# Near chunks of an attention kernel: four instead of two taken from copied scores, with the row top added by ScalarE

### What is the reference?

```python
def _cope(q, sim, pos_emb):
    G = sigmoid(sim)
    P = flip(cumsum(flip(G, -1), -1), -1)
    P = minimum(P, T_MAX - 1)                 # T_MAX = 64
    E = einsum('bnc,ct->bnt', q, pos_emb)
    w = P - floor(P)
    return w * take(E, ceil(P)) + (1 - w) * take(E, floor(P))
# x: (4, 1024, 256), 16 heads of 64
sim = einsum('bid,bjd->bij', q, k) * scale
sim = sim + _cope(q, sim, pos_emb)
attn = softmax(sim, axis=-1)
out = einsum('bij,bjd->bid', attn, v)
```

### Which lines change?

The copied scores grow from 256 to 512 keys per tile (`ZW`), so that four of the eight chunks are near and four far. The near chunks lose the product that subtracts the row's top: ScalarE adds the negated top (`shift`) to the copied scores in place, in four instructions at the head of the slot in which they are used, and TensorE then only transposes. `nf`, the row for the far chunks, and the output buffer `oraw` become single. ScalarE's order moves: the rounding behind exp 4, exp 5 ahead of projection 1 and the table, the output copy right behind exp 8, the gates behind exp 9. VectorE makes `shift` and `nf` in two instructions, and `nf`'s low part after one other instruction.

```diff
-    NB, W, ZW, WP = 4, WINDOW, 256, WINDOW + 1
+    NB, W, ZW, WP = 4, WINDOW, 512, WINDOW + 1
...
     def pe_logits(pe, g, s, c):
...
-            pe.matmul(bank[:, 0:IW], m.onesR[:, :], m.rb[:, :], start=True, stop=False)
+            if c == FCH:
+                pe.wait_ge(z_shifted, g + 1)
             for t in range(NB):
-                last = pe.matmul(bank[:, t * 128:(t + 1) * 128], zs[s % 4][:, t, (c - FCH) * 128:(c - FCH + 1) * 128],
-                                 ident[:, :], is_transpose=True, start=False, stop=(t == NB - 1))
+                last = pe.transpose(bank[:, t * 128:(t + 1) * 128], zs[s % 4][:, t, (c - FCH) * 128:(c - FCH + 1) * 128],
+                                    ident[:, :])
...
+    def act_shift(act, g, s, tiles):
+
+        act.wait_ge(row_top, g + 1)
+        for t in tiles:
+            last = act.activation(zs[s % 4][:, t, :], zs[s % 4][:, t, :], ACT.Identity, bias=m.shift[:, t:t + 1])
+        if NB - 1 in tiles:
+            last.then_inc(z_shifted, 1)
...
     def dve_row_top(dve, g, s):
-        ge(dve, row_mm, g - 1)
-        dve.tensor_tensor(nf[:, :, 0], m.top[:, :], m.zmax[:, :], ALU.max).then_inc(nf_hi, 1)
-        dve.tensor_tensor(m.top[:, :], m.top[:, :], m.zmax[:, :], ALU.max).then_inc(row_top, 1)
+        ge(dve, z_shifted, g)
+        ge(dve, row_mm, g)
+        dve.scalar_tensor_tensor(m.shift[:, :], m.zmax[:, :], -1.0, m.top[:, :], ALU.mult, ALU.min).then_inc(row_top, 1)
+        dve.scalar_tensor_tensor(m.nf[:, :, 0], m.zmax[:, :], -1.0, m.top[:, :], ALU.mult, ALU.min).then_inc(nf_hi, 1)
+
+    def dve_row_low(dve, g):
+
+        dve.wait_ge(row_top, g + 1)
         dve.wait_ge(nf_hi, g + 1)
-        dve.wait_ge(row_top, g + 1)
-        dve.tensor_tensor(nf[:, :, 32], m.top[:, :], nf[:, :, 0].bitcast(FP32), ALU.subtract).then_inc(nf_ready, 1)
+        dve.tensor_tensor(m.nf[:, :, 32], m.shift[:, :], m.nf[:, :, 0].bitcast(FP32), ALU.subtract).then_inc(nf_ready, 1)
...
     @blk.scalar
             exp(2)
+            if back:
+                act_shift(act, *back, (0, 1))
             project(0)
             exp(3)
+            if back:
+                act_shift(act, *back, (2, 3))
             scores(0)
+            exp(4)
             if mid:
                 act_round(act, mid[0])
-            exp(4)
             scores(1)
             if mid:
                 act_bytes(act, mid[0])
+            exp(5)
             project(1)
             if mid:
                 act_table(act, *mid)
-            exp(5)
             exp(6)
             scores(2)
             exp(7)
             if after:
                 act_row(act, after[0])
             scores(3)
+            exp(8)
+            if back:
+                act_out(act, *back)
+            project(2)
+            exp(9)
             if front:
                 act_gates(act, *front)
-            exp(8)
-            project(2)
-            if back:
-                act_out(act, *back)
-            exp(9)
```

More of the change, by code:

```diff
@@ L231, in near_attention @@
     far_top, row_top, nf_hi, nf_ready = sem("far_top"), sem("row_top"), sem("nf_hi"), sem("nf_ready")
+    z_shifted = sem("z_shifted")
     row_mm, row_set = sem("row_mm"), sem("row_set")
     logits_ready, exp_done, pv_done, O_copied = sem("logits_ready"), sem("exp_done"), sem("pv_done"), sem("O_copied")
-    stored = [sem("stored_even"), sem("stored_odd")]
+    stored = sem("stored")
     loaded, tokens = [sem("loaded_even"), sem("loaded_odd")], sem("tokens")
@@ L344, in pe_row @@
         for t in range(NB):
-            last = pe.matmul(m.pM[:, t * 128:(t + 1) * 128], m.nf[s % 2][:, t, :], m.identR[:, :], start=True, stop=True)
+            last = pe.matmul(m.pM[:, t * 128:(t + 1) * 128], m.nf[:, t, :], m.identR[:, :], start=True, stop=True)
         last.then_inc(row_mm, 1)
@@ L445, in act_out @@
         act.wait_ge(pv_done, (g + 1) * CHUNKS)
-        ge(act, stored[s % 2], 32 * (g // 2))
-        act.activation(m.oraw[s % 2][:, 0:IW], m.pO[0:DH + 1, 0:IW], ACT.Copy).then_inc(O_copied, 1)
+        ge(act, stored, 32 * g)
+        act.activation(m.oraw[:, 0:IW], m.pO[0:DH + 1, 0:IW], ACT.Copy).then_inc(O_copied, 1)
     def pool_fractions(gp, g, t):
@@ L484, in dve_top @@
             dve.wait_ge(S_ready, g * NB + t + 1)
-            dve.reduce_max(m.fmax[s % 2][:, t:t + 1], sl[:, 0:512], AX)
+            dve.reduce_max(m.fmax[s % 2][:, t:t + 1], sl[:, 0:512], AX, negate=True)
         if 1 in halves:
             dve.wait_ge(S_read, g * NB + t + 1)
-            dve.reduce_max(m.fmax[s % 2][:, NB + t:NB + t + 1], sl[:, 512:FAR], AX).then_inc(S_max, 1)
+            dve.reduce_max(m.fmax[s % 2][:, NB + t:NB + t + 1], sl[:, 512:FAR], AX, negate=True).then_inc(S_max, 1)
     def dve_guard(dve, g):
@@ L524, in dve_far_top @@
         ge(dve, nf_ready, g)
-        dve.tensor_tensor(m.top[:, :], fmax[:, 0:NB], fmax[:, NB:2 * NB], ALU.max).then_inc(far_top, 1)
+        dve.tensor_tensor(m.top[:, :], fmax[:, 0:NB], fmax[:, NB:2 * NB], ALU.min).then_inc(far_top, 1)
     def dve_products(dve, g):
@@ L553, in dve_row_top @@
     def dve_row_top(dve, g, s):
-        nf = m.nf[s % 2]
         dve.wait_ge(logits_summed, g + 1)
         dve.wait_ge(far_top, g + 1)
-        ge(dve, row_mm, g - 1)
-        dve.tensor_tensor(nf[:, :, 0], m.top[:, :], m.zmax[:, :], ALU.max).then_inc(nf_hi, 1)
-        dve.tensor_tensor(m.top[:, :], m.top[:, :], m.zmax[:, :], ALU.max).then_inc(row_top, 1)
+        ge(dve, z_shifted, g)
[4 more added lines that the diff above has]
+        dve.wait_ge(row_top, g + 1)
         dve.wait_ge(nf_hi, g + 1)
-        dve.wait_ge(row_top, g + 1)
-        dve.tensor_tensor(nf[:, :, 32], m.top[:, :], nf[:, :, 0].bitcast(FP32), ALU.subtract).then_inc(nf_ready, 1)
+        dve.tensor_tensor(m.nf[:, :, 32], m.shift[:, :], m.nf[:, :, 0].bitcast(FP32), ALU.subtract).then_inc(nf_ready, 1)
     def sp_store(sp, n, g, s):
@@ L569, in sp_store @@
         sp.dma_start(attnT_d[bass.ds(n, 1), h, :, part * IW:(part + 1) * IW].rearrange("a d n -> (a d) n"),
-                     m.oraw[s % 2][0:DH, 0:IW]).then_inc(stored[s % 2], 16)
+                     m.oraw[0:DH, 0:IW]).then_inc(stored, 16)
         sp.dma_start(sums_d[bass.ds(n, 1), h, part * IW:(part + 1) * IW],
-                     m.oraw[s % 2][DH:DH + 1, 0:IW]).then_inc(stored[s % 2], 16)
+                     m.oraw[DH:DH + 1, 0:IW]).then_inc(stored, 16)
     def run(eng, slot):
@@ L729, in slot @@
                 dve_covered(dve, mid[0])
+            if before:
+                dve_row_low(dve, before[0])
+            if mid:
                 dve_far_top(dve, *mid)
@@ L778, in _ @@
         sp_store(sp, PAIRS - 1, G - 1, (G - 1) % UB)
-        for par in range(2):
-            sp.wait_ge(stored[par], 32 * G // 2)
+        sp.wait_ge(stored, 32 * G)
 class NearBuffers:
@@ L801, in __init__ @@
         self.identR, self.onesR = sb("identR", [128, 128], F32R), sb("onesR", [128, 128], F32R)
-        self.nf, self.rb = two("nf", [128, 4, 128], F32R), sb("rb", [128, 512], F32R)
+        self.nf, self.rb = sb("nf", [128, 4, 128], F32R), sb("rb", [128, 512], F32R)
         self.cap, self.C, self.U = sb("cap", [128, 4 * WP]), sb("C", [128, 4 * WP]), sb("U", [128, 4 * WP])
@@ L807, in __init__ @@
         self.high_bits, self.low_bits = sb("high_bits", [128, 4 * W], I32), sb("low_bits", [128, 4 * W], I32)
-        self.zs = [sb(f"zs{i}", [128, N]) for i in range(4)]
+        self.zs = [sb(f"zs{i}", [128, 4 * 512]) for i in range(4)]
         self.fmax, self.top, self.zmax = two("fmax", [128, 8]), sb("top", [128, 4]), sb("zmax", [128, 4])
+        self.shift = sb("shift", [128, 4])
         self.pr = [sb(f"pr{i}", [128, 512]) for i in range(RING)]
-        self.oraw = two("oraw", [DH + 1, 512])
+        self.oraw = sb("oraw", [DH + 1, 512])
         self.pS, self.pT = [pb(f"pS{i}", N) for i in range(2)], [pb(f"pT{i}") for i in range(2)]
@@ L883, in _ @@
             link(dve.tensor_copy(m.identR[:, :], consts["ident"][:, :]))
-            link(dve.tensor_scalar(m.onesR[:, :], consts["ident"][:, :], 0.0, -1.0, ALU.mult, ALU.add))
-            link(dve.tensor_scalar(m.nf[0][:, :, :], consts["ident"][:, :].unsqueeze(1).broadcast_to([128, 4, 128]), 0.0, None, ALU.mult))
-            link(dve.tensor_copy(m.nf[1][:, :, :], m.nf[0][:, :, :].bitcast(FP32)))
+            link(dve.tensor_scalar(m.onesR[:, :], consts["ident"][:, :], 0.0, 1.0, ALU.mult, ALU.add))
+            link(dve.tensor_scalar(m.nf[:, :, :], consts["ident"][:, :].unsqueeze(1).broadcast_to([128, 4, 128]), 0.0, None, ALU.mult))
             for p in range(2):
```

### What did one profiled run look like?

The page is one execution under the profiler, slowest core; times in us unless marked ns, Lnnn a source line. Parts: engine busy times, 40 slices in busy tenths (PEclk is TensorE's granted clock), DMA queues, the critical chain, the costliest instruction groups (busy, mean ns, idle before and its releaser), DMA issues. The chain is left out here.

```text
span 3159.7 us, 46650 instructions
## 1 busy us (share of the span) xinstructions
PE 2983.8 (94%) x11698; PEld 1822.9 (58%) x11698; DVE 2756.8 (87%) x5565; ACT 1779.1 (56%) x3734; POOL 684.8 (22%) x1160
## 2 busy tenths in 40 slices
PE   4599999999999999999999999999999998599998
PEld 4356666666666666656665666666666665355554
DVE  5499999999999999999999999999999999266666
ACT  2366666666666666666666666666666665133332
POOL 0022221222222222222222222222222222133332
PEclk8799999999999999999999999999999999799999
DMA  3322222222222222222222222222222220244442
GB/s 127 103 57 52 52 53 52 52 66 53 53 52 53 53 53 53 66 54 53 53 53 52 53 53 62 50 52 53 52 52 53 52 47 7 55 107 108 105 110 61
DMA packets 183265, 193.20 MB, mean 61 GB/s; under 512 B 20696, under 2 KB 123232, under 8 KB 181984
## 3 DMA queue, kind: packets, MB, share of 16 engines
q1 hardware_dynamic: 181472, 186.12, 24.5%
q0 software_dynamic: 1536, 4.20, 0.3%
HBM read 63.89 MB, written 25.69 MB: 28 GB/s over the span
## 5 line engine op out<-in xcount | busy, mean ns | idle before, releaser
L372 PE MATMUL n_pO<-n_pr,n_va 128*65 128x512 f32 x2048 | 1054.6, 596 | 35.8 <-ACT n_pr L442 21.5
L442 ACT ACTIVATE n_pr<-n_pT 128x512 f32<-128x512 f32 x1024 | 598.1, 596 | 433.9 <-PE n_pT L358 307.1
L354 PE MATMUL n_pT<-n_qs,n_ks 128*128 128x512 f32 x1536 | 776.9, 587 | 0.0
L457 POOL TENSOR_TENSOR n_wX<-n_T,n_C 128x184 f32<-128x184 f32 x512 | 281.2, 549 | 1829.8 <-DVE n_T L495 1402.0
L335 PE MATMUL n_pS<-n_ks,n_qs 128*128 128x512 f32 x2048 | 595.1, 413 | 27.2 <-DVE n_fmax L488 14.7
L354 PEld LDWEIGHTS n_pT<-n_qs,n_ks 128*128 128x128 f32 x1536 | 288.8, 190 | 391.3 <-issue 386.0
L512 DVE COPY_PREDICATED n_X<-n_low_bits,n_X 128x720 f32<-128x720 uint8 (+2 forms) x384 | 414.0, 1078 | 18.6
L335 PEld LDWEIGHTS n_pS<-n_ks,n_qs 128*128 128x128 f32 x2048 | 362.8, 190 | 108.3 <-issue 48.5
L372 PEld LDWEIGHTS n_pO<-n_pr,n_va 128*65 128x65 f32 x2048 | 263.0, 136 | 257.7 <-issue 87.6
L512 DVE COPY_PREDICATED n_X<-n_high_bits,n_X 128x608 f32<-128x608 uint8 (+2 forms) x384 | 369.2, 962 | 7.1 <-ACT n_X L410 4.1
L485 DVE TENSOR_REDUCE n_fmax<-n_pS 128x1 f32<-128x512 f32 x512 | 347.7, 679 | 23.6 <-PE n_pS L335 23.5
(11 more groups left out here) (135 smaller groups left out, 3802.7 us busy)
## 6 DMA issues: line engine op xcount, KB each, us to landing
n_ks<-n_hi SPq DMA_DIRECT2D x256, 128.0 KB, 2.4
n_ks<-n_lo SPq DMA_DIRECT2D x256, 128.0 KB, 2.4
n_qs<-n_hi SPq DMA_DIRECT2D x128, 128.0 KB, 2.3
n_qs<-n_lo SPq DMA_DIRECT2D x128, 128.0 KB, 2.4
attnT_scratch<-n_oraw SPq DMA_DIRECT2D x128, 128.0 KB
aT<-attnT_scratch SPq DMA_DIRECT2D x32, 512.0 KB, 4.6
rc<-recip_scratch SPq DMA_DIRECT2D x64, 256.0 KB, 8.8
n_wd<-in_L_attn_Wkv_dram SPq DMA_DIRECT2D x64, 128.0 KB, 2.4
```

Source lines behind the costliest of these rows:

```text
L354: pe.matmul(bank[:, 0:IW], ks[:, c * 128:(c + 1) * 128], m.qs[pp][h][:, part * IW:(part + 1) * IW], start=(j == 0), stop=False)
L372: pe.matmul(m.pO[0:DH + 1, 0:IW], m.va[pp][:, c, h, :], m.pr[c % RING][:, 0:IW], start=(c == 0), stop=(c == CHUNKS - 1)).then_inc(pv_done, 1)
L442: act.activation(m.pr[c % RING][:, 0:IW], m.pT[c % 2][:, 0:IW], ACT.Exp).then_inc(exp_done, 1)
L457: gp.tensor_tensor(wX[:, t, 0:W], T[:, t, :], C[:, t, 0:W], ALU.subtract).then_inc(w_made, 1)
```

### How fast was the old version?

| what | before |
|---|---|
| time, median of three runs | 3165.89 us |
| profiled execution: time, span | 3161.42 us, 3159.7 us |
| TensorE busy (PE) | 2983.8 us (94%) |
| VectorE busy (DVE) | 2756.8 us (87%) |
| ScalarE busy (ACT) | 1779.1 us (56%) |
| GpSimd busy (POOL) | 684.8 us (22%) |
| mean of one exp of 128x512 (L442, ACT) | 596 ns |
| mean of one copy of 128x256 scores (L385, ACT) | 381 ns |
| VectorE's idle time ahead of L563 (`nf`'s low part), 1000 to 1500 us, 25 instructions | 2.6 us |

### Faster or slower?

The kernel needs nearly the same time, 0.14% less.

The changed kernel takes 3161.8 us (median of 20 runs, 3158.24 to 3165.95), the kernel before 3166.16 us beside it (3162.16 to 3168.65): ratio 0.9986, 95% interval 0.998 to 0.9992. That is 4.4 us, a seventh of a per cent, where 24 us were forecast. The profiled execution took 3163.17 us, its span 3161.5 us. The two profiled executions do not show the gain (the span before is 3159.7 us), so where the 4.4 us come from stays open.

The account below looks back on a forecast made before the run. The prediction took VectorE to bound the attention's 128 units; losing two waits of 0.1 us each would save around 0.19 us a unit, 24 us in all, giving 3142 us, range 3108 to 3170 us.

Parts of the forecast that it names:

- VectorE sets the pace, and most of TensorE's gain goes into waiting for it: Attention units: VectorE, busy 18.9 of about 20.0 us, sets the pace; most of TensorE's 1.1 us gain goes into waiting.
- VectorE gets 0.1 to 0.25 us a unit back, 24 us in all: Attention: expected saving of 0.1 to 0.25 us a unit, around 0.19 us, 24 us in all.
- The first wait: VectorE's wait ahead of the low part of the row: 2.6 us in 25 units, 0.1 us a unit, can be lost.
- The second wait: VectorE's waits for other engines: 2.6 us in the 500 us stretch, 0.1 us a unit, can be lost.
- The shifts cost TensorE some 0.5 us: ScalarE's shifts end about when TensorE wants the unit's first near chunk: a likely stall of some 0.5 us, paid by 1.1.
- its 1.1 us: TensorE loses eight wide products and gains eight transposes: 1.8 less 0.7, about 1.1 us a unit, 140 us if sole limit.
- The strongest way to the other side: Longer score copies and shifts delay ScalarE for VectorE's maxima, table and rounding: 0.2 us a unit, 26 us, 3192 us; slower 0.15.

### Why was the prediction wrong?

**The main cause.** VectorE sets the pace of the attention before and after, and the change leaves its unit as long as it was: 20.07 us before, 20.06 us after, by the start times of an instruction that runs once a unit. The waits that VectorE was to lose came back at other instructions. With VectorE's maxima over the scores shortened, the kernel before fell from 3165.9 to 3131.2 us and the changed kernel from 3161.8 to 3097.8 us; with one wait between VectorE's own instructions taken earlier and nothing else touched, the changed kernel fell by 11 us; with ScalarE's shifts left out, by only 5 us.

- *VectorE sets the pace, and most of TensorE's gain goes into waiting for it.* Right. TensorE is busy 83 us less over the execution, and its idle time ahead of the scores rose from 3.6 to 53.5 us in 2000 us; 29.4 us of that waited for VectorE's maxima and 13.8 us for transfers of what VectorE computes. Another 16.3 us came in ahead of the transposes, for ScalarE's shifts. The Trainium skill (Trainium Kernel Development and Optimization, Best Practices) would not have the busy share of matmuls taken for a measure of how near TensorE is to its limit, and takes occupancy as good enough for the other engines. The trace agrees in part: TensorE showed 98% busy in the stretch before, VectorE 95%, and shortening VectorE still took 35 us off that kernel. But TensorE was near its limit too: VectorE's waits for its scores then rose from 7.9 to 45.2 us in 2000 us, and the unit stopped at 19.84 us.

- *VectorE gets 0.1 to 0.25 us a unit back, 24 us in all.* This is the step that failed. It measured 0.01 us a unit, and 4.4 us of time. The sum took two waits as gains, 0.1 us ahead of the low part of the row and 0.1 us for other engines, and supposed that nothing takes their place.

  The first wait moved one instruction on. Before, in the 25 units of 1000 to 1500 us (busy us, mean ns | idle us ahead):

```profile
L563 DVE TENSOR_TENSOR n_nf<-n_top,n_nf 128x4 fp32r<-128x4 f32 x25 | 4.2, 168 | 2.6
...
L525 DVE TENSOR_TENSOR n_top<-n_fmax 128x4 f32<-128x4 f32 x25 | 4.1, 163 | 0.3
```

  After, it was 0.8 us ahead of the low part, and 2.6 us ahead of the next instruction, the far top (the top over the keys outside the window), which waits for that low part: 3.4 us for the two, against 2.9 before. With the far top made to wait for the two instructions that read its output tile, and no longer for the low part, the changed kernel took 3150.9 us.

  The second wait was read too low. The 2.6 us are the waits for TensorE's scores and for ScalarE's table; the same stretch has a third row, for ScalarE's gates, and with it VectorE waits 7.6 us for other engines, 0.3 us a unit:

```profile
DVE n_C L471 <- ACT n_gates L383: 5.0, 13, 2.5
```

  And these waits were swapped for others. Over 2000 us (400 to 2400), before and then after:

```profile
DVE n_C L471 <- ACT n_gates L383: 8.8, 32, 2.5
DVE n_fmax L485 <- PE n_pS L335: 7.9, 24, 0.5
...
DVE n_X L512 <- ACT n_X L410: 3.5, 9, 0.8
```

```profile
DVE n_X L521 <- ACT n_X L411: 11.1, 16, 1.0
...
DVE n_T L504 <- ACT n_U L398: 6.6, 9, 2.1
DVE n_C L480 <- ACT n_gates L384: 4.6, 11, 2.5
```

  The wait for the scores went and the one for the gates shrank, but the one for the table grew and one for the rounding came in: 20.2 us before, 22.3 us after. ScalarE has 3.0 us more work a unit and does the table and the rounding later in its order. With the shifts left out the kernel took 5 us less, and 10.6 us for the table and 4.1 us for the rounding stayed, so most of these waits come with the rest of what changed for ScalarE, its order or the longer copies; which of the two, no run shows.

- *The shifts cost TensorE some 0.5 us, which its 1.1 us pays.* The mechanism was right: in one slot of the changed kernel the first near chunk starts 0.37 us later behind its values than the second, and 0.79 us later in one slot with four wide products put back on TensorE. But what is left, 0.6 us by that sum, is smaller. With VectorE shortened in both kernels the change is worth 33 us, 0.28 us a unit (19.84 against 19.56). This is a rough figure for TensorE, as VectorE was not fully out of the way in either. With 0.9 us of products put back, the unit grew by 0.29 us, so some 0.6 us were free, and TensorE's own path is, as an estimate that takes TensorE to set the pace there, 20.35 less 0.92, about 19.4 us, against 19.84. By both estimates, TensorE's side gained 0.3 to 0.4 us. Besides the wait for the shifts, ScalarE waits for the single output buffer's store where it had two (18.1 us in 2000), and the value products wait for that copy; its share was not tried by itself. The single row for the far chunks cost VectorE nothing that shows: no idle time (0.0 us in 2000) stands ahead of the instruction of the changed kernel that waits for it.

- *The strongest way to the other side: ScalarE late for VectorE, 0.2 us a unit.* The mechanism came, for the table and the rounding and not for the maxima: 14.2 us of new waits in 2000 us, 0.14 us a unit. But 12.1 us of waits for the scores and the gates went, so they were enough to cancel the gain, not to turn it.

### What carries over to other kernels?

Where two engines both look full, shorten one of them in a trial and see whether the time follows, before planning to relieve the other: here relieving TensorE of 1.1 us a unit, by its own count, could give, as an estimate, no more than the 0.3 us that VectorE spent waiting for other engines (7.6 us in 25 units), and those waits were swapped for others. Count all of the pacing engine's waits before taking some as the gain. When a wait inside the pacing engine is to be saved by moving an instruction, look at what the instruction behind it waits for: a wait on the moved one's signal moves with it. And work given to an engine with room still costs if it makes that engine later for the one that sets the pace.

### What was not expected of the hardware?

Shortening VectorE's maximum from 512 to 128 keys made other VectorE instructions longer. The two instructions that split the bits went from 547 and 531 ns to 800 and 725 ns and the predicated copies from 1081 to 1133 ns, while GpSimd's two products went from 546 and 541 ns to 746 and 756 ns. The same came with the shorter maximum in the kernel before (bits 546 to 695 ns, products 546 to 678 ns). The maxima ran beside GpSimd's work; once they were short, VectorE's next instructions met it. In one slot of the changed kernel GpSimd's last product ends at 1220.58 us, and the two bit instructions after it, from 1221.06 us, take 0.53 us each; in one slot with the shorter maximum a product runs from 1209.23 to 1210.04 us, and the bit instructions, from 1208.83 and 1209.60 us, take 0.84 us each. The Trainium skill (SBUF — State Buffer, Who interferes with whom) has it that on trn2 a `tensor_reduce` never contends with GpSimd for the port pair the two engines share, while `tensor_scalar` can; the trace agrees in direction, since the bits are a `tensor_scalar` and grew by some 0.2 us each. So 1.6 us a unit taken off the maxima lowered VectorE's busy time by only 0.8 us a unit (1895.7 us in 99.7 units against 1863.1 us in 102.3, of 2000 us).

ScalarE's addition of a column to 512 elements of SBUF takes 711 ns in the mean and 1.32 us for two in a row, more than an exp of 512 elements from PSUM, by which the estimate went (596 ns, and 1.07 to 1.11 us for two in a row).
